# Expert results added to each token's DRAM row by accumulating scatters instead of gathered at the end

## What was changed

After the routing, a pair (token number, weight as a float) is scattered for each slot into a second DRAM tensor, `notes`, whose empty slots point to 128 spare rows behind the 1,024 of a third, `total`. The residual of all tokens is written to `total` while the blocks run. For each block the 128 notes are loaded, GpSimd multiplies the block's result by the weights, and one indirect DMA with `compute_op=ALU.add` adds the rows in `total`; each waits for the one before. At the end two DMAs copy `total` to the output. The store of each block, the 16 gathers and VectorE's weighted sums are gone. Results are kept in eight buffers in place of four. Beside the hunks shown, ScalarE's and GpSimd's waits on `cleared` go from 16 to 48, and semaphores are renamed.

```diff
@@ -109,6 +109,8 @@
 
         flags = mask_add[:, :, :].rearrange("p b k -> p (b k)")
         before_me, ones_b = flags[:, 0:P], flags[:, P:2 * P]
+        note = flags[:, 2 * P:2 * P + 8 * NT].bitcast(U32).rearrange("p (n c) -> p n c", c=2)
+        note_in = sb("note_in", [P, 4, 2], U32)
         region_b = sb("region_b", [P, NE], BF16)
         mine = sb("mine", [P, 2, 2 * GROUP, NE], BF16)
         mine_sum = sb("mine_sum", [P, 2, NE], BF16)
...
@@ -162,9 +164,9 @@
         silu_buf = ctxT[:, :].rearrange("p (s n) -> p s n", s=2)
         prod_buf = ctx_tok[:, :, :].rearrange("p t c -> p (t c)").rearrange("p (s n) -> p s n", s=2)
         actT = kT[:, 0:1024].rearrange("p (s n) -> p s n", s=2)
-        y_out = kT[:, 1024:2048].rearrange("p (s n) -> p s n", s=4)
-        y0 = reg_a[:, 2048:4096].rearrange("p (t d) -> p t d", t=NT)
-        y1 = reg_b[:, :].rearrange("p (t d) -> p t d", t=NT)
+        y_out = [kT[:, 1024 + DM * i:1024 + DM * (i + 1)] for i in range(4)]
+        y_out += [probs[:, 4 * i:4 * i + 4, :].rearrange("p b n -> p (b n)") for i in range(4)]
+        note_new = reg_e[0:SLOTS // P, 2048 + DM:2048 + 2 * DM].bitcast(U32).rearrange("p (r c) -> p r c", c=2)
         zeros = reg_e[:, 2048:2048 + DM]
         nb = norm_buf
 
...
@@ -183,6 +185,8 @@
         hT_l = act_r[:, 2048:4096].rearrange("p (t k n) -> p t k n", t=NT, k=KC)
 
         rows = nc.dram_tensor("rows", (SLOTS, DM), F32).ap()
+        notes = nc.dram_tensor("notes", (SLOTS, 2), U32).ap()
+        total = nc.dram_tensor("total", (NB * SQ + P, DM), F32).ap()
 
         psum = [ctx.enter_context(nc.psum_tensor(f"bank{i}", [P, BANK], F32)) for i in range(8)]
         Y = psum[0:4]
...
@@ -275,6 +280,8 @@
             sp.wait_ge(S["consts"], 1)
             sp.dma_start(rows.rearrange("(n p) d -> p n d", p=P),
                          zeros.unsqueeze(1).broadcast_to([P, SLOTS // P, DM])).then_inc(cleared, 16)
+            sp.dma_start(total[NB * SQ:, :], zeros).then_inc(cleared, 16)
+            sp.dma_start(notes.rearrange("(p r) c -> p r c", r=P), note_new).then_inc(cleared, 16)
             sp.wait_ge(S["wp_mm"], 8)
             load("wo1", wo_raw, a["wo1"])
             load("wk1", wk1T, a["wk1T"])
...
@@ -289,10 +296,11 @@
 
             row_at = {i: 1024 * i for i in range(NE)}
 
-            def store_y(k):
-                src = y_out[:, k % 4, :]
-                dst = rows[1024 * k:1024 * k + P, :] if k < NE else rows[bass.ds(row_at[k], P), :]
-                sp.dma_start(dst, src).then_inc(st_y[k % 4], 16)
+            def note_of(k):
+                if k >= 4:
+                    sp.wait_ge(added, 16 * (k - 3))
+                src = notes[1024 * k:1024 * k + P, :] if k < NE else notes[bass.ds(row_at[k], P), :]
+                sp.dma_start(note_in[:, k % 4, :], src).then_inc(ld_note[k % 4], 16)
 
             def weights(i, e):
                 e = a["gu"][e], a["dn"][e]
...
@@ -331,17 +339,24 @@
                                  a["gu"][bass.ds(e, 1)].rearrange("e p n -> (e p) n")).then_inc(ld_w[i % 4], 16)
                     sp.dma_start(W[i % 4][:, 2048:3072],
                                  a["dn"][bass.ds(e, 1)].rearrange("e p n -> (e p) n")).then_inc(ld_w[i % 4], 16)
-                k = i - 4
-                sp.wait_ge(S["y_out"], k + 1)
-                store_y(k)
-            for k in range(BLOCKS - 4, BLOCKS):
-                sp.wait_ge(S["y_out"], k + 1)
-                store_y(k)
-            ov = a["out"].rearrange("(t p) d -> p t d", p=P)
-            for g in range(NT // 2):
-                sp.wait_ge(S["out_ready"], g + 1)
-                sp.dma_start(ov[:, 2 * g:2 * g + 2, :], norm_buf[:, 2 * g:2 * g + 2, :]).then_inc(stored, 16)
-            sp.wait_ge(stored, 16 * NT // 2)
+                if i == 5:
+                    sp.wait_ge(S["out_ready"], 1)
+                    sp.dma_start(total[0:NB * SQ, :].rearrange("(t p) d -> p t d", p=P), nb[:, :, :]).then_inc(total_set, 16)
+                if i == 6:
+                    sp.wait_ge(noted, 16 * 2 * NT)
+                    for n in range(4):
+                        note_of(n)
+                if i > 6:
+                    if i == 7:
+                        sp.wait_ge(S["y_added"], 1)
+                    note_of(i - 3)
+            for n in range(BLOCKS - 3, BLOCKS):
+                note_of(n)
+            sp.wait_ge(added, 16 * BLOCKS)
+            for hf in range(2):
+                sp.dma_start(a["out"][HALF * hf:HALF * (hf + 1), :].rearrange("(q r) d -> q (r d)", q=16),
+                             total[HALF * hf:HALF * (hf + 1), :].rearrange("(q r) d -> q (r d)", q=16)).then_inc(stored, 16)
+            sp.wait_ge(stored, 32)
 
 
         class Unit:
...
@@ -1506,13 +1521,15 @@
                 link(dve.reciprocal(tiny[:, 3, :], tiny[:, 2, :]))
                 link(dve.tensor_scalar(tiny[:, 3, :], tiny[:, 3, :], tgates[:, 3:4], None, ALU.mult))
                 link(dve.tensor_tensor(tiny[:, 4, :], tiny[:, 1, :], tiny[:, 3, :], ALU.mult))
+                dve.tensor_copy(note[:, :, 1].bitcast(F32).rearrange("p (t j) -> p j t", j=2),
+                                tiny[:, 3:5, :]).then_inc(S["slot"], 1)
 
             def residual(t):
                 if t == 0:
                     for g in range(2):
                         dve.wait_ge(scattered[g], 16 * 2 * GROUP)
-                dve.scalar_tensor_tensor(out=nb[:, t, :], in0=x1[:, t, :], scalar=tgates[:, 3:4], in1=x_res[:, t, :],
-                                         op0=ALU.mult, op1=ALU.add)
+                return dve.scalar_tensor_tensor(out=nb[:, t, :], in0=x1[:, t, :], scalar=tgates[:, 3:4],
+                                                in1=x_res[:, t, :], op0=ALU.mult, op1=ALU.add)
 
             def rows_turned(i):
                 dve.wait_ge(S["xg_mm"], i + 1)
...
@@ -1532,32 +1549,24 @@
 
             def take_y(i):
                 dve.wait_ge(S["y_mm"], i + 1)
-                if i >= 4:
-                    dve.wait_ge(st_y[i % 4], 16 * (i // 4))
-                dve.tensor_copy(y_out[:, i % 4, :], R[2 + i % 2][:, 0:DM]).then_inc(S["y_out"], 1)
-
+                if i >= 8:
+                    dve.wait_ge(added, 16 * (i - 7))
+                dve.tensor_copy(y_out[i % 8], R[2 + i % 2][:, 0:DM]).then_inc(S["y_out"], 1)
+
+            share()
             rows_turned(0)
             for i in range(BLOCKS + 1):
                 if i + 1 < BLOCKS:
                     rows_turned(i + 1)
                 if i < BLOCKS:
                     product(i)
-                if i == 0:
-                    share()
                 if i >= 1:
                     take_y(i - 1)
-                    if i <= NT:
-                        residual(i - 1)
-
-            for t in range(NT):
-                if t % 2 == 0:
-                    dve.wait_ge(ld_y[t // 2], 64)
-                for j, y in enumerate((y0, y1)):
-                    ins = dve.scalar_tensor_tensor(out=nb[:, t, :], in0=y[:, t, :], scalar=tiny[:, 3 + j, t:t + 1],
-                                                   in1=nb[:, t, :], op0=ALU.mult, op1=ALU.add)
-                    link(ins) if j == 0 else None
-                if t % 2 == 1:
-                    ins.then_inc(S["out_ready"], 1)
+                    if i <= NT // 2:
+                        residual(2 * i - 2)
+                        ins = residual(2 * i - 1)
+                        if i == NT // 2:
+                            ins.then_inc(S["out_ready"], 1)
 
 
         @block.gpsimd
...
@@ -1575,7 +1584,9 @@
             pool.memset(neg_half[:, :], -0.5)
             pool.memset(eps8[:, :], EPS)
             link(pool.memset(pos_half[:, :], 0.5))
-            pool.memset(zeros, 0.0).then_inc(S["consts"], 1)
+            pool.memset(zeros, 0.0)
+            pool.memset(note_new[:, :, 1], 0)
+            pool.iota(note_new[:, :, 0], [[1, P]], base=NB * SQ, channel_multiplier=0).then_inc(S["consts"], 1)
             rstd_of(0, (0,))
             pool.wait_ge(S["ctx_high"], 1)
             pool.tensor_tensor(ctxT_l, ctxT[:, :], f(ctxT_h), ALU.subtract).then_inc(S["ctx_low"], 1)
...
@@ -1688,6 +1699,7 @@
             key_blocks(0)
             key_blocks(1)
             key_blocks(2)
+            pool.iota(note[:, :, 0].rearrange("p (t j) -> p t j", j=2), [[P, NT], [0, 2]], base=0, channel_multiplier=1)
             pool.memset(ones_b, 1.0).then_inc(S["consts"], 1)
             pool.wait_ge(S["consts"], 2)
             pool.affine_select(before_me, ones_b, [[1, P]], ALU.is_gt, 0.0, base=0,
...
@@ -1716,13 +1728,26 @@
             rstd_of(4, (1,))
             scatter(0, range(2 * GROUP))
             scatter(1, range(2 * GROUP))
-            for k in range(4):
-                pool.wait_ge(st_y[k], 16 * turns[k])
-            for t in range(NT):
-                for j, y in enumerate((y0, y1)):
-                    n = 2 * t + j
-                    pool.indirect_dma_start(y[:, t, :], None, rows,
```

(34 more changed lines are left out.)

## The program it belongs to

```python
def _moe(x_flat, Wr, Wg, Wu, Wd):          # x_flat 1024 x 256, 8 experts, inner width 512
    logits = x_flat @ Wr.T
    top_logits, top_idx = jax.lax.top_k(logits, 2)
    probs = jax.nn.softmax(top_logits, axis=-1)
    cw = jnp.zeros((T, NUM_EXPERTS)).at[jnp.arange(T)[:, None], top_idx].add(probs)
    hg = jnp.einsum('eih,th->eti', Wg, x_flat)
    hu = jnp.einsum('eih,th->eti', Wu, x_flat)
    y = jnp.einsum('ehi,eti->eth', Wd, silu(hg) * hu)
    return jnp.einsum('eth,te->th', y, cw)
...
return residual + moe_out                  # in _L1_ffn_ref
...
x = x + tanh(g_ffn[1]) * _L1_ffn_ref(layernorm(x))
```

## Where the time went without the edit

| | before |
|---|---|
| timed runs, us | 725.68 (724.89 to 730.54) |
| the profiled execution's own time, us | 726.54 |
| its span, us | 724.7 |
| TensorE matmuls busy, us (share of the span) | 603.6 (83%) |
| VectorE / ScalarE / GpSimd busy, us | 383.5 / 311.5 / 240.4 |
| DMA queue of SyncE, ScalarE: MB moved, share of 16 engines | 68.10, 26.7% |
| DMA queue of GpSimd: MB moved, share of 16 engines | 4.20, 1.8% |
| stretch 620 to 660 us: TensorE busy, DMA share | 40.00 us, 0.93 |
| stretch 700 to 725 us: TensorE busy, DMA share | 0.00 us, 0.40 |

### Profiler output for the unedited kernel

The page is one execution under the profiler, slowest core; times in us unless marked ns, Lnnn a source line. Parts: engine busy times, 40 slices in busy tenths (PEclk is TensorE's granted clock), DMA queues, the critical chain, the costliest instruction groups (busy, mean ns, idle before and its releaser), DMA issues.

```text
span 724.7 us, 12737 instructions
## 1 busy us (share of the span) xinstructions
PE 603.6 (83%) x4839; PEld 485.7 (67%) x4839; DVE 383.5 (53%) x787; ACT 311.5 (43%) x624; POOL 240.4 (33%) x262
## 2 busy tenths in 40 slices
PE   1698998999998987899999968899842999999930
PEld 0587888888988976778888856456741566666620
DVE  5256667667667566554555556568841333222213
ACT  2388777777777354545444422424410211112200
POOL 4155445445444222334322135944053000000034
PEclk9999999999999999999999998989955999999975
DMA  9993100000030004000000000110142489999614
GB/s 330 376 354 136 50 2 1 1 0 0 0 131 1 2 1 147 1 1 1 0 0 1 1 1 1 42 47 2 44 189 87 160 311 312 324 314 313 211 58 130
DMA packets 31867, 73.92 MB, mean 102 GB/s; under 512 B 3537, under 2 KB 23249, under 8 KB 28113
## 3 DMA queue, kind: packets, MB, share of 16 engines
q1 hardware_dynamic: 28960, 68.10, 26.7%
q0 software_dynamic: 1536, 4.20, 1.8%
q10 hardware_dynamic: 1328, 1.05, 0.6%
HBM read 56.69 MB, written 16.65 MB: 101 GB/s over the span
## 4 chain that ended last, share of the span: by engine, by line
PE 60%; DVE 16%; POOL 9%; issue 7%; ACT 4%; DMA 2%; POOLq 0%; DVEq 0%; ACTq 0%; SPq 0%
PE bank L834 11%; PE bank L410 10%; PE bank L411 8%; PE bank L412 8%; PE bank L854 6%; POOL rnorm L1612 4%; PE bank L442 3%; PE bank L639 2%; DVE sumsq L1236 2%; PE bank L476 1%; DVE norm_buf L1240 1%; PE bank L844 1%; PE bank L704 1%; DVE norm_buf L1161 1%; DVE bn L1153 1%
## 5 line engine op out<-in xcount | busy, mean ns | idle before, releaser
L410 PE MATMUL bank<-w_r,act_r 128*128 128x256 f32 x256 | 77.6, 303 | 10.7 <-DVE w_r L1257 6.8
L411 PE MATMUL bank<-w_r,act_r 128*128 128x256 f32 x256 | 72.1, 282 | 0.0
L412 PE MATMUL bank<-w_r,act_r 128*128 128x256 f32 x256 | 72.0, 281 | 0.0
L1588 POOL TENSOR_TENSOR probs<-probs,srec 128x512 f32<-128x512 f32 x32 | 33.4, 1044 | 111.9 <-DVE srec L1333 71.0
L1240 DVE TENSOR_TENSOR norm_buf<-norm_buf,rnorm 128x512 f32<-128x512 f32 x64 | 42.7, 689 | 49.9 <-POOL rnorm L1612 49.9
L1131 ACT ACTIVATE ctxT<-bank 128x512 f32<-128x512 f32 x23 | 13.8, 598 | 116.8 <-PE bank L834 116.8
L1222 DVE TENSOR_TENSOR act_r<-bank,act_r 128x512 fp32r<-128x512 f32 x64 | 41.1, 683 | 42.9 <-ACT act_r L883 42.9
L1612 POOL TENSOR_TENSOR rnorm<-sumsq_eps,neg_half 128x4 f32<-128x4 f32 (+1 forms) x48 | 61.4, 1279 | 3.8
L410 PE MATMUL bank<-w_r,xT_h 128*128 128x256 f32 x144 | 45.8, 318 | 17.3 <-DVE w_r L1229 6.9
L410 PEld LDWEIGHTS bank<-w_r,act_r 128*128 128x128 f32 x256 | 48.5, 190 | 15.2 <-issue 8.2
L883 ACT ACTIVATE norm_buf<-bank 128x512 f32<-128x512 f32 x64 | 38.1, 596 | 44.9 <-PE bank L412 44.8
(11 more groups left out here) (234 smaller groups left out, 1551.1 us busy)
## 6 DMA issues: line engine op xcount, KB each, us to landing
reg_c<-in_gu SPq DMA_DIRECT2D x12, 1024.0 KB, 5.4
rows<-reg_e SPq DMA_DIRECT2D x1, 10240.0 KB, 32.3
reg_c<-in_dn SPq DMA_DIRECT2D x12, 512.0 KB, 6.4
reg_d<-in_gu SPq DMA_DIRECT2D x6, 1024.0 KB, 5.7
reg_e<-in_gu SPq DMA_DIRECT2D x5, 1024.0 KB, 5.7
reg_c<-in_wo SPq DMA_DIRECT2D x2, 2048.0 KB, 12.3
reg_d<-in_dn SPq DMA_DIRECT2D x6, 512.0 KB, 6.4
reg_d<-rows SPq DMA_DIRECT2D x23, 128.0 KB, 3.0
```

The costliest lines, as they stand in the source:

```text
L410: pe.matmul(out, lh, rh, start=start, stop=False, skip_group_check=True)
L411: pe.matmul(out, lh, rl, start=False, stop=False, skip_group_check=True)
L412: return pe.matmul(out, ll, rh, start=False, stop=stop, skip_group_check=True)
L1588: pool.tensor_tensor(p, p, srec[:, c, :].unsqueeze(2).broadcast_to([P, 8, SQ]), ALU.mult).then_inc(L["prob"], 1)
```

## Measured

New time over old: 1.0215, so slower.

| | before | after |
|---|---|---|
| timed runs, us | 725.51 (724.89 to 730.54) | 743.40 (740.33 to 744.14) |
| ratio to before, 95% interval | 1 | 1.0215 (1.0185 to 1.0244) |
| the profiled execution's own time, us | 726.54 | 740.33 |
| its span, us | 724.7 | 738.5 |

The account below looks back on a forecast made before the run. The expert stage was taken as paced by TensorE, a block every 5.82 us with weights streaming beside it. From 725.7, 18 saved at the end and 5 added for a stall gave 712.7, predicted as 713 us, range 702 to 740.

Parts of the forecast that it names:

- what is saved at the end: After the last matmul: 30.0 us of store, gathers, sums and output store shrink to some 12 us, saving 18.
- an add of 5.0 us beside the weights, beginning at 596: Chained adds beside weight loads: 5.0 us each, under a block's 5.82, starting near 596, nearly catching up by the end.
- strongest way to the other side: Adds take 6.2 us beside the weights: 23 from 596 end at 739, about 745 us with the copy; slower by over 1%: 0.24.
- the wait before block 6: Weight queue waits for all residuals; block 6's weights go out about 588.5, not 581.6; 5 us charged, later starts included.

## Looking back

### Why the prediction was wrong

**The main cause of the slowdown is the serial chain of adds.** Each block's accumulating scatter waits for the one before; beside the weights it takes 6.03 us from the start of one add to the start of the next, more than the 5.82 us of a block. The chain begins at 605.0 us, with four results waiting, and never catches up: when it issues the add of block 15, at 695.2, VectorE has already copied the result of block 18 (693.7). It is 15 us behind when TensorE is done: last product over at 714.2, last add issued at 729.0. With the adds going to two tensors in turn, so that each waits only for the one before the last, and with the second tensor left out of the output, the kernel took 726.58 us in place of 743.40 (ratios to the kernel before of 1.0008 and 1.0215): the chain costs 2.07% of 725.5, 15.0 us. In the traces 13.0 us of it stand behind TensorE's last product (13.3 us from its start to the end, in place of 26.3). The 15.0 are nearly the whole measured loss of 15.6 (2.15%). What adding the two tensors together at the end would cost was not measured.

**Right: what is saved at the end.** The prediction let the gathers, sums and stores behind the last matmul, 30.0 us, shrink to 12, a saving of 18. With the chain out of the way, the time from the last product's start to the end was 13.3 us against 32.0 before: 18.7 saved. The last copy took 5.6 us (732.9 to 738.5), near the 6 estimated. In the change as made only 5.7 us of the saving arrive (26.3 against 32.0), as 13.0 of it go to the adds still queued.

**Wrong, the step that turned the forecast: an add of 5.0 us beside the weights, beginning at 596.** The step held that this is under the period of a block, so that the adds would nearly catch up, and the sum (725.7 - 18 + 5) had no term for the chain. Its own numbers did not bear that out: 23 adds of 5.0 from 596 end at 711 and a copy of 6 at 717, 5 us behind the end that the sum implies (694.7 + 5 + 12 = 711.7). An add landed in 5.0 to 5.5 us there (medians), where 3.8 was measured with the DMA engines free, and between a landing and the next issue pass another 0.74 us (610.26 to 611.00 for the first), for which the estimate had no term. The chain also began 9 us later than estimated: the write of `total` went out at 594.0, where 588.5 was expected, and the first notes, loaded behind it and behind block 6's weights on the same queue, landed at 603.6. Together: 9 late and 22 periods longer by 0.64 (5.64 on average against 5.0), 14, put the end of the chain 23 us behind the estimate. The prediction's own strongest way to the other side, an add of 6.2 us and an end at about 745, was in kind what happened. That its 745 is so near 743.4 is in part luck: it began the chain 9 us too early and gave every add 6.2 us, where the periods average 5.64. 743.4 lies beyond the stated range of 702 to 740, and 713 was named as the likeliest.

Beside the weights, the addition itself is the smaller part of what makes an add slow. With a plain write in its place and all waits kept the kernel took 730.20 us: 5.53 us for a period beside the weights in place of 6.03, but 3.23 in place of 4.59 alone. The Trainium skill, DMA: Bandwidth & Descriptors, section Issuing engines are not separate DMA queues, says that transfers of all issuing engines run on the same 16 DMA engines and interleave. The traces agree: landing rose from 3.8 us to between 5.0 and 5.5 once the weights kept the engines at a share of 0.90.

**Right in kind, too small: the wait before block 6.** The queue that loads the weights first waits for all residuals, so block 6's weights went out at 595.0 in place of 581.6. 5 us were charged, for the wait of TensorE and the later starts. That wait was 5.06 us, but then the granted clock stood at 0.52 for 5 us, and block 8 waited another 2.1 for rows, since the same queue next waited for the first add. With the adds on two totals, computing the residuals before block 0 and writing `total` then took the time from 726.58 to 716.10; by the ratios, 1.0008 to 0.9859, this cost 10.8 us, twice what was charged. In the traces the time from block 0's first matmul to the last product fell from 148.8 to 139.2 us.

**Missing: the scatters of notes.** The sum had no term for the 16 scatters of 128 pairs of 8 bytes, 16 KB in all. They landed in 10.3 us at the median, where a scatter of 128 rows of 1 KB lands in 2.4, and the first loads of rows beside them took 14.6 us in place of 2.5, so that block 0 began 8.5 us behind the issue of its rows and not 2.1. With both other costs already removed, leaving them out as well took the time from 716.10 to 708.10 us: 8.0 us by these medians, 9.5 by the ratios (0.9859 and 0.9728). Moved behind the first rows they cost more, 756.59 us: a 1 MB load of weights beside them took 25.8 us. The Trainium skill, DMA: Bandwidth & Descriptors, section Specifications, says that transfers under 512 bytes fall below line rate, as the engine does a read-modify-write for them. The low rate is in the trace of the kernel with the scatters moved (engines busy at a share of 1.00 while moving 96 GB/s, against 0.86 and 300 before); that a read-modify-write is the reason no run here shows. In the changed kernel itself the engines were busy at a share of only 0.31 from 552 to 562, at 47 GB/s, while the first rows took their 14.6 us; so busy engines are not the whole of it, and what held those loads stays open.

The account, by the ratios (each to the kernel before, run beside it on the same chip): 19.7 us gained (0.9728), 15.0 lost to the chain, 10.8 to the late loads, 9.5 to the notes; 15.6 us slower. By the medians alone the three losses are 16.8, 10.5 and 8.0 us. The intervals of the last two ratios are wide (0.6% either way, 4.6 us), so the split between the second and third loss is rough. The 19.7 gained are also an upper bound, as that kernel neither merges the second tensor nor writes notes. The three losses were taken away in this order, and another order would divide them somewhat differently; with the chain in place, computing the residuals early saved 10.1.

### What to carry to other kernels

A serial chain of DMAs beside a pipeline must be priced with the pipeline's own traffic in flight, and with the steps between landing and next issue: here 6.03 us against 4.59 alone. If that is not clearly below the period of the pipeline, break the chain (two targets in turn saved 15 us here, before the cost of adding them together, which was not measured), and keep waits for it off the queue that issues the pipeline's loads. That small scattered records are few bytes does not make them cheap: 16 KB in 8-byte pieces cost 8.0 to 9.5 us, more than the 5.6 us of the copy of 1 MB at the end.

### What the runs showed of the hardware that had not been expected

- 8-byte scatters hold up others: 128 pairs landed in 10.3 to 16.0 us (medians), and beside them loads took 14.6 us (128 KB, 2.5 otherwise) and 25.8 us (1 MB, 5.6 otherwise).
- An accumulating scatter of 128 rows of 1 KB to DRAM landed in 3.8 us with the DMA engines free, a plain one of the same rows in 2.5. GpSimd was busy 1.58 us with the accumulating issue and 1.02 with the plain one.
- The multiplication by a per-row scalar on GpSimd (128x256 float32) took 0.92 us alone, and 1.49 where it followed an accumulating issue directly, its recorded time overlapping that of the issue (it starts at 606.10, the issue lasts from 604.99 to 606.64). How the two share the engine no run here separates.
